# The loads of the turned adjacency issued from GpSimd's queue instead of SyncE's

**Profile.** How to read it: one execution, slowest core, us unless ns; L and a number is a source line. 1 busy time by engine, 2 the same in 40 slices (tenths; PEclk the granted TensorE clock), 3 DMA queues, 4 the chain that set the end, 5 groups by cost and what they waited for, 6 DMA issues and landing times.

```text
span 389.0 us, 14039 instructions; the slowest of 8 cores (385.4 to 389.0 us)
## 1 busy us (share of the span) xinstructions
PE 365.8 (94%) x6103; PEld 301.8 (78%) x6103; DVE 321.0 (83%) x641; ACT 309.6 (80%) x440; POOL 40.8 (10%) x59
## 2 busy tenths in 40 slices
PE   7899878999999999999999989799999899999991
PEld 7676564777678667776786678698999899999991
DVE  1679839787886897888878987899999999699784
ACT  2666674688578666887897897899999999979994
POOL 0300100010111010101110111111001101100021
PEclk9999999999999999999999999999999999999996
DMA  7979998599697795697996645135302501400015
GB/s 206 302 143 281 207 250 211 168 242 187 163 272 192 142 264 165 177 282 169 259 203 118 176 83 111 53 99 85 72 17 58 114 3 17 46 5 3 5 49 173
DMA packets 49016, 56.16 MB, mean 144 GB/s; under 512 B 35949, under 2 KB 38202, under 8 KB 48570
## 3 DMA queue, kind: packets, MB, share of 16 engines
q1 hardware_dynamic: 48378, 53.66, 55.7%
q0 software_dynamic: 576, 1.60, 3.5%
HBM read 43.12 MB, written 2.14 MB: 116 GB/s over the span
## 4 chain that ended last, share of the span: by engine, by line
PE 71%; DVE 6%; issue 5%; ACT 4%; DMA 2%; POOL 1%; SPq 1%; POOLq 0%; DVEq 0%
PE acc L1227 28%; PE e_ps L399 16%; PE out_ps L453 6%; PE out_ps L445 6%; PE out_ps L446 6%; PE pT_ps L431 3%; PE x_ps L474 2%; DMA adj_in<-adj 2%; PE y_ps L382 2%; PE x_ps L464 1%; ACT x_all L1360 1%; PE acc L1231 1%; SPq L258 1%; ACT probs L603 1%; DVE probs L805 1%
## 5 line engine op out<-in xcount | busy, mean ns | idle before, releaser
L1227 PE MATMUL acc<-v,masks 128*128 128x65 f16 x4096 | 129.2, 193 | 3.7 <-issue 2.4
L1227 PEld LDWEIGHTS acc<-v,masks 128*128 128x128 fp8e4 x4096 | 128.3, 97 | 4.7 <-issue 2.8
L1326 ACT ACTIVATE masks<-probs,d_huge 128x2048 fp8e4<-128x2048 f32 (+1 forms) x60 | 102.3, 1791 | 0.0
L445 PE MATMUL out_ps<-h_hi,pT_hi 128*128 128x257 f16 x256 | 59.8, 274 | 0.9 <-ACT gat L619 0.9
L446 PE MATMUL out_ps<-h_lo,pT_hi 128*128 128x256 f16 x256 | 59.5, 273 | 0.0
L399 PE MATMUL e_ps<-xT_hi,y_hi 128*128 128x512 f16 x128 | 48.5, 379 | 1.0 <-DVE bankmax L780 0.9
L399 PE MATMUL e_ps<-xT_hi,y_lo 128*128 128x512 f16 x128 | 48.5, 379 | 0.0
L399 PE MATMUL e_ps<-xT_lo,y_hi 128*128 128x512 f16 x128 | 48.5, 379 | 0.0
L611 ACT ACTIVATE pT_hi<-pT_ps 128x512 f16<-128x512 f16 x64 | 38.0, 593 | 7.3 <-PE pT_ps L431 7.2
L780 DVE CUSTOM_DVE_ANT_0 probs<-e_ps,edge_bias 128x512 f32<-128x512 f32 x64 | 43.4, 681 | 0.1
L1453 DVE SCALAR_TENSOR_TENSOR masks<-masks,adjT 128x1024 int32<-128x1024 int32 (+1 forms) x40 | 40.2, 1006 | 1.8 <-ACT masks L1326 1.7
(11 more groups left out here) (156 smaller groups left out, 542.8 us busy)
## 6 DMA issues: line engine op xcount, KB each, us to landing
adj_in<-adj SPq DMA_DIRECT2D x32, 512.0 KB, 5.2
adjT_in<-adj_turned SPq DMA_DIRECT2D x32, 512.0 KB, 6.2
probs<-s_rows SPq DMA_DIRECT2D x24, 128.0 KB, 2.9
probs<-xT SPq DMA_DIRECT2D x4, 512.0 KB, 8.6
x_all<-x SPq DMA_DIRECT2D x4, 512.0 KB, 11.5
out<-x_all SPq DMA_DIRECT2D x16, 128.0 KB, 1.9
v<-values POOLq DMA_DIRECT2D x12, 130.0 KB, 3.9
q<-w SPq DMA_DIRECT2D x1, 512.0 KB, 4.8
```

What stands on the lines that cost most here:

```text
L445: nc.tensor.matmul(out_ps[:, 0:C + 1], w_hi, h3_hi[:, j, :], start=(j == 0), stop=False)
L1227: ins = nc.tensor.matmul(into, weights, v[:, h % 2, l, j, m], start=(first and unit == m == l == 0), stop=True, skip_group_check=True)
L1326: nc.scalar.activation(mask_bytes[:, slot(NT * h + j), 0, cols, j % 2], s_row, ACT.Relu, bias=d_huge[:, h, j:j + 1], scale=HUGE, saturate= ...
```

**Timings so far.**

| what | value |
|---|---|
| time, median of 3 runs | 391.87 us (391.8 to 393.31) |
| profiled execution: time / span of the slowest core | 390.79 / 389.0 us |
| TensorE matmul busy | 365.8 us (94% of the span) |
| VectorE busy | 321.0 us (83%) |
| ScalarE busy | 309.6 us (80%) |
| GpSimd busy | 40.8 us (10%) |
| chain that ended last: TensorE / VectorE / ScalarE / DMA / GpSimd | 71 / 6 / 4 / 2 / 1% of the span |
| loads of the turned adjacency | 32 of 512 KB, 6.2 us from issue to landing, issued from 5.7 to 234.6 us |
| loads of the untransposed adjacency | 32 of 512 KB, 5.2 us to landing |

**Reference program.**

```python
def layer0(inp, adj, W1, W2, W3):
    h1, h2, h3 = inp @ W1, inp @ W2, inp @ W3
    e = leaky_relu(einsum('bnd,bmd->bnm', h1, h2), 0.2)
    e = where(adj > 0, e, -1e12)
    return relu(softmax(e, -1) @ h3)

x = layernorm(x + layer0(x, adj, ...))
# layer 1: q = x @ W; logits e_src[i] + e_dst[j] per head, leaky_relu, masked by adj,
# softmax over j, weighted sum of q, elu; then layernorm(x + ...)
```

**Modification.** The function `load_turned_edges` moves from SyncE's program to GpSimd's. GpSimd issues the first three loads after its subtractions at the start, the fourth after the power for the weights' norm, and then one load ahead of each `invert_deviation` and one behind each `add_q`. The waits on ScalarE's `linked` stay the same.

```diff
@@ sync_program
-            def load_turned_edges(n):
-                j, half = divmod(n, 2)
-                if n > 1:
-                    sp.wait_ge(linked_full, n - 1)
-                sp.dma_start(adjT_in[:, half], adj_turned[j * P:(j + 1) * P, half * EDGE_HALF:(half + 1) * EDGE_HALF]
-                             ).then_inc(adjT_loaded[half], 16)
...
-            load_turned_edges(0)
-            load_turned_edges(1)
             for half in range(2):
                 load_edges(1, half)
...
             for t in range(NT - 1):
                 if t == S_PART_AT[0]:
                     store_s(0)
-                load_turned_edges(2 * t + 2)
...
                 turn_low(t + 1, 0)
                 if t == 0:
                     load_edges(3, 0)
-                if t < NT - 2:
-                    load_turned_edges(2 * t + 3)
                 turn_low(t + 1, 1)
...
-            load_turned_edges(2 * NT - 1)
@@ gpsimd_program
+            def load_turned_edges(n):
+                j, half = divmod(n, 2)
+                if n > 1:
+                    pool.wait_ge(linked_full, n - 1)
+                nc.gpsimd.dma_start(adjT_in[:, half], adj_turned[j * P:(j + 1) * P, half * EDGE_HALF:(half + 1) * EDGE_HALF]
+                                    ).then_inc(adjT_loaded[half], 16)
...
+            for n in range(3):
+                load_turned_edges(n)
             pool.wait_ge(square_sum_full, 1)
             nc.gpsimd.tensor_tensor(scale[:, 0:1], square_sum[:, 1:2], st.minus_half[:], ALU.pow
                                     ).then_inc(inverse_norm_full, 1)
...
+            load_turned_edges(3)
             for t in range(NT):
+                if t < NT - 1:
+                    load_turned_edges(min(2 * t + 4, 2 * NT - 1))
                 invert_deviation(t)
                 if t >= 1:
                     add_q(t)
+                if t < NT - 3:
+                    load_turned_edges(2 * t + 5)
```

**Outcome.** Change in run time: +3.2%.

With the change the kernel takes 405.93 us (median of 4 runs: 403.65, 403.78, 408.08 and 410.32) against 392.35 us before (4 runs, 391.8 to 393.31): 13.6 us slower by these medians. The ratio is 1.0324, 95% interval 1.0239 to 1.0409; it and the other ratios leave out slow executions, those with a die at a lowered clock or over 1.5% above the fastest of the same kernel, here the one at 410.32 us. It compares means, 405.17 with 392.45 us, which are 12.7 us apart.

A forecast was written before the change was run, and what follows sets the result against it. The prediction took layer 0's attention steps to be bound by TensorE, working in order and fed by a tight relay through VectorE, ScalarE and GpSimd. It summed 391.9 plus 3 to 395 us, range 391 to 401.

The forecast's parts named there:

- At the start ... up to 1 us lost: First two loads, leaving near 20 us instead of 5.7, compete with x and the first transposes: up to 1 us lost.
- SyncE's queue is not what the steps wait for: Attention steps: TensorE waited only 2.9 us for transposed low parts and 2.0 us for the normalised tile; small gain.
- Rstd comes 0.3 us later ... TensorE loses 0 to 0.5 us in each of 15 steps: In attention steps, GpSimd's load issue delays the power 0.3 to 0.8 us; TensorE loses 0 to 7 us, about 3.
- The second load of a step follows the sum of q and harms nothing: In each attention step, GpSimd issues the second load after the sum of q, at no cost.
- The early waits of 2.9 us vanish: Low transposes no longer behind 512 KB loads in SyncE's queue; early waits vanish: 389.5 us; faster by over 0.5%: chance 0.12.

**Why the prediction was right in its direction and wrong in its size.**

**Measured outcome.** The kernel became 13.6 us slower (405.93 against 392.35 us); the prediction said 395, with a range up to 401. Its direction came from the right two causes, but their sizes were the wrong way round: the one that carried the 3 us of the forecast was worth 2.2 us, the one put at no more than 1 us was worth some 8 us on the median core.

**The main cause.** The first two loads of the turned adjacency went from 5.7 us on SyncE's queue to 19.8 us on GpSimd's, where they run beside x, the next adjacency tile and the first transposing DMAs. These transposes land late (14.38 us in the chain of the slowest core), TensorE stands 11 to 16 us for them on seven of eight cores between 28 and 65 us (before, 3.3 us at most), and runs at 1.2 GHz for some 5 us behind the hole on the slowest core. Putting these two loads back to their old place on SyncE's queue, and nothing else, brought the time from 405.93 to 399.14 us and the second step back to its old place (on the median core GpSimd's power of that step starts at 65.3 us, at 73.7 us with the change and at 65.5 us before). Moving only the first four loads to GpSimd cost 9.1 us by itself (400.91 against 391.80 us). The late start alone is harmless: with all loads on SyncE's queue and these two just as late, the kernel took 390.33 us against 390.91 us, by one execution and its trace, in which no core waits over 4.2 us. So the early stall takes the second queue. Whether the late start is needed too is not shown: in no kernel did GpSimd issue these two loads as early as 5.7 us.

**"At the start ... up to 1 us lost": the step that failed.** The prediction named this collision, with the right times (5.7 and about 20 us) and the right neighbours (x and the first transposes), and sized it at 1 us without a row for it. The median core lost 8.2 us by the second step. The profile of before could have warned: in its row of DMA engines (busy tenths in 40 slices of 9.7 us) they are 70% busy or more up to 49 us, and TensorE already waited 2.9 us for exactly these transposes, which had no slack left.

```profile
DMA  7979998599697795697996645135302501400015
```

**"SyncE's queue is not what the steps wait for": true, and too narrow.** The question was what the queue does for the transposes, not whether SyncE is short of time. In one queue the loads are issued between the transposes, in the order of the program; between two queues the program sets no such order. That this order is what protected the transposes is an argument; the runs show that they land later without it. On core 7, which had the longest stall, the kernel with the change moved 2.25 MB between 36 and 54 us with transposes landing in 14.3 us; with the same two loads equally late but on SyncE's queue, 4.71 MB and 8.1 us. Over all cores the slowest transpose took 20.4 us with the change, 12.3 us before, and 12.2 us with the loads late on SyncE's queue. The Trainium skill, page "DMA: Bandwidth & Descriptors", section "Queues, rings and completion order", says that each DMA engine takes turns between the queues that have work, packet by packet. The trace agrees in so far as transposes and x land later when these loads run beside them on a second queue (x in 12.4 to 15.0 us over the cores, against 9.2 to 11.6 us before and 9.9 to 11.4 us with the loads late on SyncE's queue); the turn-taking itself is not seen in it.

**"Rstd comes 0.3 us later ... TensorE loses 0 to 0.5 us in each of 15 steps": right.** In the step read, GpSimd's issue took 0.53 us, the power waited 0.32 us for it, VectorE 0.23 us, and a step grew by 0.155 us (52.68 against 52.06 us for four), 2.2 us in all, where the prediction had about 3 and counted 15 steps. With the power put ahead of the load, VectorE's wait for rstd went from 6.2 to 1.1 us and four steps took 52.06 us again. Timed, that kernel was at 401.70 us, but its interval overlaps that of the kernel with the change.

**"The second load of a step follows the sum of q and harms nothing": true for GpSimd's relay only.** That load meets the step's transposes. In the profiled run two cores had a second stall, near 177 to 195 us; on the slowest one transpose took 18.52 us, and the power after it came 9.3 us later than in before's rhythm (23.23 against 13.91 us from one power to the next). Of the time, which is that of the slowest core, these stalls were worth up to 4.7 us in that run: the longest span of a core without one is 401.5 us, against 406.2 us. With the first two loads back on SyncE's queue and the power ahead of the load, 1 to 3 us remained (392.18 and 394.01 against 390.91 us), with such stalls on six cores. That they come from the second queue is argued, not shown: holding the loads back until the transposes had landed removed TensorE's later waits for transposes, but made ScalarE wait up to 19.7 us for the loads, and the kernel took 404.63 us.

**"The early waits of 2.9 us vanish" (the way to a faster kernel): the reverse happened.** Leaving SyncE's queue made the early waits 11 to 16 us on seven of eight cores. (Without the 2.9 us, 391.9 us would have been 389.0 us, not the 389.5 us of the prediction.)

**What stays open.** Why transposes land so late beside bulk loads on a second queue, and why only some cores stall later, no run here tells. On core 7 the DMA engines were not idle meanwhile: between 36 and 54 us its packets took 119.6% of the 16 engines' time for 2.25 MB, against 107.8% for 4.71 MB with all loads on SyncE's queue. It is open, too, whether GpSimd's own loads were held up behind their issue. The issues took 0.53 to 0.86 us each, and over all 32 the moved loads landed sooner than before (median 4.9 against 6.2 us), but the one issued in that window landed in 10.5 us on core 3 and 15.4 us on core 7, against 8.8 and 7.6 us as medians with all loads on SyncE's queue.

**What to carry to other kernels.**

A queue that is not short of time can still be doing a job: which transfers share it can matter to a small, urgent one among them. Before a bulk load is moved to another queue, look at which waits on DMA already end on the critical path and how busy the DMA engines are there, and move the steady loads and the first ones as two separate changes, since the first ones also change their start time. Where the load goes to an engine with work in a relay, put it behind that work: here this was the difference between 0.155 us a step and none.

**What the runs showed of the hardware that was not expected.**

- Two 512 KB loads issued near 20 us cost nothing measurable on the queue of the transposing DMAs (390.33 against 390.91 us, one execution), and on GpSimd's queue (together with the two that follow) 9.1 us.
- A transposing DMA landed in 4.5 us as the median of the slowest core before, and in 12.3 us at worst on any core; beside loads on a second queue it took up to 20.4 us (core 7 with the change).
- The moved loads themselves landed sooner as a median of 32 (4.9 against 6.2 us), though the packets of both queues together took 248 us of the 16 engines' time in place of 230 us for the same bytes.
- The hole in TensorE's work is paid twice: the granted clock was 0.50 from about 44 us, inside the hole, to about 58 us, so for some 5 us after the work went on at 52.4 us, with 12 matmuls in 4.36 us in place of 2.59 us.
